# Six extra constant products per slot on TensorE in a second attention layer

### Which function is being tuned?

```python
x = x + _L1_xattn_ref(_layernorm(x), ctx_512, Wq, Wkv, Wo)

def _L1_xattn_ref(x, z, Wq, Wkv, Wo):
    Q = (x @ Wq.T).reshape(B, xN, NUM_HEADS, HEAD_DIM)
    KV = (z @ Wkv.T).reshape(B, zN, 2, NUM_HEADS, HEAD_DIM)
    attn = jnp.einsum('bqhd,bkhd->bhqk', Q, KV[:, :, 0]) * SCALE
    attn = jax.nn.softmax(attn, axis=-1)
    O = jnp.einsum('bhqk,bkhd->bqhd', attn, KV[:, :, 1]).reshape(B, xN, DIM)
    return O @ Wo.T
```

### What does the change do?

Each slot of the second attention layer in which natural scores are formed gets six products of the bf16 identity with the constant `mask_nat` (128 x 256), written to the first half of the bank which the scores then overwrite. The wait for that bank moves ahead of them; the waits for the keys and for the stacked queries stay behind them. In the slots of stages -2 to 0, which have no scores, the same six products are run without a wait. The last four stages get none. No result uses the products.

```diff
+BUSY = 6
             def ctx_scores(b, u):
 
+                at_least(pe, A.nat_free[u % 2], 2 * b + u // 2)
+                for _ in range(BUSY):
+                    pe.matmul(nat_ps[u % 2][:, 0:T], identb[:, :], mask_nat[:, :, :], start=True, stop=True)
                 if u == 0:
                     if b == 0:
                         pe.wait_ge(kc_in, 32)
                     pe.wait_ge(A.stack_in, 96 * (b + 1))
-                at_least(pe, A.nat_free[u % 2], 2 * b + u // 2)
                 for i in range(2):
...
             for s, k in ctx_slots():
                 if alive(s - 1):
                     ctx_scores(s - 1, k)
+                elif s < 1:
+                    for _ in range(BUSY):
+                        pe.matmul(nat_ps[k % 2][:, 0:T], identb[:, :], mask_nat[:, :, :], start=True, stop=True)
                 e, b = ctx_shared(s, k, "a")
```

### What does the profiler show before the change?

One profiled execution on the slowest core, in us unless ns is written; L12 is line 12 of the kernel. 1 busy time (PEld: TensorE's weight loads), 2 busy tenths in 40 slices (PEclk: granted clock), 3 DMA queues, 4 the chain that ended last, 5 costly groups with the idle time before them and its releaser, 6 DMA issues. The chain is left out here.

```text
span 1434.7 us, 22584 instructions
## 1 busy us (share of the span) xinstructions
PE 1220.8 (85%) x6991; PEld 696.1 (49%) x6991; DVE 838.3 (58%) x2567; ACT 507.7 (35%) x1000; POOL 348.2 (24%) x540
## 2 busy tenths in 40 slices
PE   5179999999996799999999996678786539999993
PEld 4046666666664344444444442344443316666662
DVE  2266666766662666667766654455665535555554
ACT  2025555555564223322332321333333213333331
POOL 2323233332300000000000001333554542222221
PEclk9989999999998799999999998676667659999997
DMA  7976544545412994000000000111111011111114
GB/s 184 219 213 164 113 103 101 122 95 124 96 43 64 284 275 185 1 1 0 0 1 0 0 0 6 46 31 40 46 44 44 32 43 43 41 41 43 43 41 187
DMA packets 118160, 113.29 MB, mean 79 GB/s; under 512 B 14960, under 2 KB 109936, under 8 KB 115552
## 3 DMA queue, kind: packets, MB, share of 16 engines
q1 hardware_dynamic: 113728, 102.80, 28.8%
q0 software_dynamic: 4320, 9.12, 1.9%
HBM read 49.72 MB, written 54.69 MB: 73 GB/s over the span
## 5 line engine op out<-in xcount | busy, mean ns | idle before, releaser
L880 ACT ACTIVATE region<-bank 128x512 f32<-128x512 f32 x136 | 81.2, 597 | 238.1 <-PE bank L1648 238.0
L846 ACT ACTIVATE region<-bank 128x512 f32<-128x512 f32 x256 | 139.2, 596 | 61.6 <-PE bank L1515 61.1
L1224 DVE TENSOR_TENSOR region<-region,bank 128x512 f32<-128x512 f32 x136 | 93.4, 687 | 112.8 <-PE bank L1651 100.1
L1660 PE MATMUL bank<-region 128*128 128x512 f32 x272 | 140.6, 598 | 5.9 <-DVE region L1232 3.5
L1648 PE MATMUL bank<-region 128*128 128x512 f32 x272 | 140.9, 600 | 0.8 <-ACT region L871 0.8
L1651 PE MATMUL bank<-region 128*128 128x512 f32 x272 | 139.8, 595 | 0.0
L686 POOL TENSOR_SCALAR var_e<-mv 128x2 f32<-128x2 f32 (+1 forms) x40 | 9.0, 225 | 510.1 <-DVE mv L1009 510.1
L1054 DVE TENSOR_REDUCE nmax<-bank 128x2 f32<-128x512 f32 x128 | 88.0, 688 | 54.9 <-PE bank L1488 54.4
L776 POOL DMA_INDIRECT y_dram<-region,meta_i x71 | 68.1, 959 | 180.2 <-ACT region L967 176.9
L1417 DVE COPY region<-bank 128x512 f32<-128x512 f32 x71 | 49.1, 691 | 81.7 <-PE bank L1820 81.7
L1229 DVE TENSOR_TENSOR region<-region,bank 128x512 f32<-128x512 f32 x128 | 88.0, 688 | 13.0
(11 more groups left out here) (263 smaller groups left out, 2429.9 us busy)
## 6 DMA issues: line engine op xcount, KB each, us to landing
xs_dram<-yu SPq DMA_DIRECT2D x1, 17884.0 KB, 70.8
region<-own_q_scr SPq DMA_DIRECT2D x16, 768.0 KB, 6.0
region<-kc_scr SPq DMA_DIRECT2D x2, 3072.0 KB, 50.7
own_q_scr<-q_parts SPq DMA_DIRECT2D x32, 192.0 KB, 2.8
region<-own_k_scr SPq DMA_DIRECT2D x32, 192.0 KB, 5.7
region<-q_parts SPq DMA_DIRECT2D x96, 64.0 KB, 2.5
region<-xs_dram SPq DMA_DIRECT2D x71, 68.0 KB, 1.8
own_q_scr<-q_parts SPq DMA_DIRECT2D x32, 128.0 KB, 2.8
```

The lines of the kernel that those rows point to most:

```text
L846: act.activation(PR_OWN[u % 4][:, i, :], tr_ps[i][:, :], ACT.Exp, scale=SCALE).then_inc(O.probs[i], 1)
L880: act.activation(hid_s[:, slot, :], gate_ps[slot][:, :], ACT.Silu).then_inc(f.s_ready, 1)
L1224: dve.tensor_tensor(hid_t[:, slot, :], hid_s[:, slot, :], up_ps[slot][:, :], ALU.mult)\
L1660: pe.matmul(y_ps[:, :], w_down, hid_h[:, 1 - slot, :], start=(u == 1), stop=(u == units))\
```

### What were the times without the change?

| what | value |
|---|---|
| three runs | 1432.48, 1436.99, 1437.62 us |
| profiled execution | 1436.79 us, its span 1434.7 us |
| TensorE busy (matmuls), whole span | 1220.8 us (85%) |
| VectorE, ScalarE, GpSimd busy | 838.3, 507.7, 348.2 us |
| granted TensorE clock, 840 to 860 us (layer before) | 1.00 |
| granted clock, 900 to 920, 920 to 940 us | 0.50, 0.88 |
| granted clock, 980 to 1000, 1000 to 1020, 1020 to 1040, 1040 to 1060 us | 0.76, 0.50, 0.76, 0.50 |
| granted clock, 1200 to 1220 us (layer behind) | 1.00 |

### What was expected?

With TensorE's clock high for most of the stage, the chain through GpSimd and the transfers was to bound a batch: eleven intervals of 145 us against 161.7 us, 17 us less, giving 1420 us (range 1402 to 1444 us).

### Faster or slower?

New time over old: 0.9883, so faster.

The changed kernel takes 1418.59 us (median of four runs, 1417.11 to 1421.85) against 1435.25 us: a ratio of 0.9883, with a 95% interval of 0.9858 to 0.9907, so 16.7 us less. Its profiled execution took 1418.11 us, with a span of 1416.3 us.

A forecast was written before the change was run, and what follows sets the result against it.

The forecast's parts named there:

- TensorE sets the pace only while its clock is low: Second attention layer: a batch takes 16.31 us at 1.2 GHz with hardly an idle moment, 11.25 us at 2.4 GHz.
- the products would be paid from idle time: Second attention layer: at the high clock TensorE has room for the 2.9 us of extra work per batch.
- The price: Added products in a batch's four slots: 0.12 us each at the high clock, 0.24 us at the low; 2.9 or 5.8 us.
- they act in two ways: Products partly fill the 3.67 us wait for the query stack and make TensorE seamless at the low clock, raising it sooner.
- The hole: TensorE's wait for the query stack, through GpSimd and six transfers: 3.67 us in one piece, the clock low again after it.
- GpSimd's chain and the transfers bound the batches late in the stage: With the clock high, this chain bounds a batch: 13.5 us for the eight intervals after the scatters begin.
- The size of the batches: Second attention layer: three intervals of 12.3 us before the scatters, eight of 13.5 us after; 145 us against 161.7 us.
- The way to the other side: Holes still lower the clock; half the batches pay 5.8 us each: about 30 us more, 1467 us; slower given 0.18.

### Why was the prediction right?

The main cause is the clock. With the products the granted clock in the middle of the layer is 0.95 of 2.4 GHz where it was 0.65, and a batch, measured from one output projection to the next between the first and the twelfth, takes 12.70 us where it took 14.70 us. With the products of the lead-in and the moved wait kept but none in the slots with scores, the clock is 0.60 and the time 1433.52 us, not told apart from the kernel before; with the products of those slots alone it is 0.96 and 1417.95 us, all of the gain. So neither the moved wait nor a high start does it. Executions of the unchanged kernel show the same link: 1430.10 us came with a mean clock of 0.914 over the whole span, 1444.04 us with 0.893.

Point by point:

- That TensorE sets the pace only while its clock is low was right by the times. Moving GpSimd's splitting of the queries ahead of its scatters shortens the waits for the stacked queries in either kernel. Without the products that brought 0 us (ratio 0.9996, 0.9962 to 1.0029), with them 13.6 us (1405.00 us). But these waits were there before as well: without the products the move cut them from 11.3 to 4.7 us between the first and the twelfth projection, and TensorE was then busy for 138.6 us in place of 131.4 us, at a clock of 0.61 in place of 0.66. The batch at the low level had been read as having hardly an idle moment; TensorE was busy for 14.4 of its 16.31 us.
- That the products would be paid from idle time was right: at the high level a batch of the kernel before took 11.25 us early in the stage, of which TensorE was busy for 8.1 us, and one of the changed kernel 11.35 us with 10.4 us busy, although 4 x 0.66 = 2.6 us of work were added. The price had been put at 2.9 us (5.8 us at the low level, where 4 x 1.28 = 5.1 us were measured), since it was taken from the difference of two pairs.
- That they act in two ways, by filling the hole ahead of the stacked queries and by leaving the engine few pauses at the low level, was right. The products of the first slot alone, ahead of that hole, left 1426.35 us at a clock of 0.82; those of the other three slots alone 1422.12 us at 0.89. Neither keeps the clock as high as both do (0.95), and the two gains (9.6 and 12.4 us) don't add up to that of both (16.7 us). The time with the other three slots isn't told apart from that with all four. The hole was given as what brings the clock down, but it was ahead of only some of the falls: in the kernel before the clock also fell at 948 and at 992 us, and in the 11 us ahead of either TensorE waited for nothing longer than 1.3 us.
- That GpSimd's chain and the transfers bound the batches late in the stage was right: short batches of about 11.6 us and long ones of 15.4 to 16.2 us took turns, and with the splitting moved the mean fell from 12.70 to 11.91 us, with the total wait for the stacked queries down from 12.5 to 2.4 us.
- The size of the batches was off, and no row stood behind its two figures. Of the eleven intervals between the first and the twelfth projection three had been put at 12.3 us and eight at 13.5 us, 145 us in all; they took 11.5 and 13.15 us, 139.7 us in all. For the first three a bound through GpSimd had been assumed that isn't there: in all three together TensorE waited 1.1 us for the stacked queries. Nor do the scatters begin behind the third interval: the first one came at 986.09 us, in the fifth. The error of 5.3 us was mostly cancelled by two terms that the sum didn't have: 1.3 us lost ahead of the first projection, and 2.2 us in the four intervals after the twelfth, where a long batch now falls. So 1420 us were forecast and 1418.59 us came; that they lie so close is in part luck.
- The way to the other side was that the remaining holes bring the clock down again and again, so that the products are paid at the low level for half of the batches. The falls do occur: each of the three longest waits between the first and the twelfth projection (3.84, 3.63 and 3.61 us) came with a stretch at 0.50, from 1001 to 1003, 1028 to 1031 and 1052 to 1058 us. But they are short. From 1028 to 1031 us TensorE was busy throughout, and from 1031 to 1036 us its clock was 1.00. After a wait of 3.67 us the kernel before stayed at 0.50 from 1038 to 1066 us, busy for 25.8 of these 28 us.

The Trainium skill, "TensorE: Matmul & The Clock Gate", section "HAM oscillation — how this bites in real kernels", says of a kernel that waits for a transfer in every iteration that its clock falls each time, so that the next iteration starts at the low level. The trace agrees for the wait of 3.63 us, with a granted clock of 0.70 from 1026 to 1030 us after 1.00 ahead of it. The same page's section "A second HAM failure mode: psum-queue depth-cycling" has an engine whose clock changes to and fro because of frequent short pauses between groups of products. The kernel before with the splitting moved agrees: from 940 to 1060 us its longest wait was 2.0 us, and its clock was 0.50 from 938 to 988 us, 1.00 from 989 to 999 us and 0.50 from 1000 to 1033 us.

### What carries over to other kernels?

Where the granted clock of a stage lies between its two levels and TensorE is busy mainly because it is slow, work without use can shorten the stage. Here it gave the whole gain in every slot of the stage, and a good half of it ahead of the largest holes alone. Price it at the high level against the waits that a batch has there, and look for what bounds the batch once the engine is fast, since that is the next thing to move: here one reordering on GpSimd was worth nothing before and 13.6 us after. A warm-up ahead of the stage gave nothing here, since the clock was low again behind the next wait, of 5.6 us, and without products in the stage it was 0.60 from 930 to 1070 us.

### What did the runs show of the hardware?

The clock fell without a long wait. Two stretches of the kernel before, with the columns as above; between 930 and 949 us no wait of TensorE was longer than 1.3 us:

```profile
930.00:948.00 18.00, 12.24 (x93) 6.78 (x92) 11.67 (x44) 7.33 (x16) 6.19 (x16) 1.00 0.18 46
949.00:981.00 32.00, 28.59 (x128) 14.79 (x124) 16.49 (x66) 10.20 (x23) 9.57 (x22) 0.50 0.11 27
```

Nor did a busy engine raise it: without products, but with the splitting moved, the granted clock was 0.50 from 940 to 980 us, while TensorE was busy for 36.4 of those 40 us. And 12.4 us of work in the 20 us of the lead-in at a clock of 0.93 didn't help the next 20 us: a wait of 5.6 us lies between, and the clock was 0.50 there, as in the kernel before.
